# Offset convolution of a deformable layer: even pixel rows multiplied once by two tiles' weights

## The diff under test

The weights' vertical shifts are stored in the order 1, 2, 0, so that shift 2 and shift 0 lie side by side. The even pair of image rows that lies between two tiles of a step is the lower neighbour (shift 2) of the tile above and the upper neighbour (shift 0) of its own tile. It is now loaded once and multiplied by both sets of weights, 162 columns, into the neighbouring sums of both tiles. The first and the last even pair of a step serve one tile each, 81 columns, and so does the odd pair (shift 1) of every tile.

```diff
-                    for x, t in mine[0:2] if part == 1 else mine[2:]:
-                        for dy in range(3):
+                    for x in range(2) if part == 1 else range(2, many + 1):
+
+                        if x <= many:
+                            lo, hi = max(x - 1, 0), min(x + 1, many)
                             for k in range(KC):
-                                ins = pe.matmul(psum[:, 5, x * NV:(x + 1) * NV], uta[:, k, (2 * t + dy) * W:(2 * t + dy) * W + P], woff_sb[:, k, dy, :],
-                                                start=dy == 0 and k == 0, stop=dy == 2 and k == KC - 1)
-                    if part == (3 if len(mine) > 2 else 1):
+                                ins = pe.matmul(psum[:, 5, lo * NV:hi * NV], uta[:, k, 2 * (t0 + x) * W:2 * (t0 + x) * W + P],
+                                                woff_sb[:, k, 2 if x == 0 else 1:2 if x == many else 3, :].rearrange("p d m -> p (d m)"),
+                                                start=x == 0 and k == 0, stop=x == many and k == KC - 1, skip_group_check=True)
+                        if x < many:
+                            for k in range(KC):
+                                pe.matmul(psum[:, 5, x * NV:(x + 1) * NV], uta[:, k, (2 * (t0 + x) + 1) * W:(2 * (t0 + x) + 1) * W + P], woff_sb[:, k, 0, :],
+                                          start=False, stop=False, skip_group_check=True)
+                    if part == (3 if many > 2 else 1):
                         ins.then_inc(a_vert, 1)
...
-    woff = np.ascontiguousarray(ok.transpose(3, 2, 0, 1, 4))
+    woff = np.ascontiguousarray(ok.transpose(3, 2, 0, 1, 4)[:, :, (1, 2, 0)])
```

More of the change, by code:

```diff
@@ L860, in stage_one @@
                     b, j = divmod(m, A_STEPS)
-                    mine = list(enumerate(a_tiles(m)))
+                    t0, many = a_tiles(m)[0], len(a_tiles(m))
                     if m == 0:
```

## The computation

```python
x = x + _dcnv2(_ln_c(x), kernel, bias, offset_kernel, offset_bias)
t = _to_tokens(x)
t = t + _moe(_ln_t(t), router_w, w1, b1, w2, b2)      # 8 experts, top 2

def _dcnv2(x, kernel, bias, offset_kernel, offset_bias):
    off = conv3x3_same(x, offset_kernel) + offset_bias    # 27 values per pixel
    oyox, mask = off[..., :18], sigmoid(off[..., 18:])
    # 9 taps: bilinear samples of the padded image at base + tap + offset, times mask
    ...
    return einsum('bhwc,cf->bhwf', map_all, kernel) + bias
```

## The kernel as it stood

| what | value |
|---|---|
| time, median of 3 (lowest to highest) | 2689.9 us (2680.3 to 2690.55) |
| profiled execution, its own time | 2674.32 us |
| its span | 2672.5 us |
| TensorE busy over the span | 2366.2 us (89%) |
| VectorE / GpSimd / ScalarE busy | 71% / 69% / 59% |
| the products that change (L870), TensorE busy | 192.8 us, 1536 instructions |
| their first and last start | 20.5 and 540.4 us |
| of them before 100 us | 377 instructions, 56.1 us |

### Its profile

How to read it: one execution, slowest core, us unless ns; L and a number is a source line. 1 busy time by engine, 2 the same in 40 slices (tenths; PEclk the granted TensorE clock), 3 DMA queues, 4 the chain that set the end, 5 groups by cost and what they waited for, 6 DMA issues and landing times. The chain is left out here.

```text
span 2672.5 us, 48542 instructions
## 1 busy us (share of the span) xinstructions
PE 2366.2 (89%) x14600; PEld 2114.5 (79%) x14600; DVE 1898.9 (71%) x5467; ACT 1565.8 (59%) x3767; POOL 1850.9 (69%) x1735
## 2 busy tenths in 40 slices
PE   7899999968998998989998998899898987899592
PEld 7799898857987887878787887788787876798491
DVE  3689889767776778668876878677867786675012
ACT  3555555435655666567655665566665664677383
POOL 1555666877667777777777777777777777764534
PEclk9899999989999999999999999999999999999796
DMA  8999999989989999999999999999999998995464
GB/s 253 330 396 400 405 388 357 320 318 343 363 287 333 361 336 329 330 343 372 342 331 333 365 354 329 335 370 344 334 345 344 345 342 287 333 352 187 139 184 127
DMA packets 367759, 867.49 MB, mean 325 GB/s; under 512 B 49033, under 2 KB 177289, under 8 KB 367249
## 3 DMA queue, kind: packets, MB, share of 16 engines
q0 software_dynamic: 190464, 671.20, 69.0%
q1 hardware_dynamic: 175776, 191.60, 21.2%
q10 hardware_dynamic: 1264, 1.59, 0.2%
HBM read 723.38 MB, written 140.85 MB: 323 GB/s over the span
## 5 line engine op out<-in xcount | busy, mean ns | idle before, releaser
L822 DVE SCALAR_TENSOR_TENSOR arena<-arena,plan_st 128x256 f32<-128x256 f32 x3456 | 1413.3, 478 | 430.6 <-ACT arena L529 426.7
L435 POOL DMA_INDIRECT arena<-corner_table,plan_st x1152 | 1241.0, 1077 | 457.2 <-issue 255.9
L896 PE MATMUL psum<-wc_sb,bt 128*128 128x256 f32 x4608 | 1139.2, 391 | 159.0 <-ACT bt L534 158.2
L896 PEld LDWEIGHTS psum<-wc_sb,bt 128*128 128x128 f32 x4608 | 858.2, 194 | 291.8 <-ACT bt L534 189.2
L529 ACT ACTIVATE arena<-arena,plan_st 128x256 f32<-128x256 f32 x1152 | 562.1, 506 | 658.3 <-DMA arena<-corner_table,plan_st 649.3
L980 PE MATMUL psum<-ident,arena 128*128 128x128 f32 x2304 | 353.7, 277 | 20.7 <-DVE arena L822 20.6
L466 POOL DMA_INDIRECT yg<-ysort,pos x256 | 258.8, 1011 | 149.5 <-issue 71.8
L980 PEld LDWEIGHTS psum<-ident,arena 128*128 128x128 f32 x2304 | 293.3, 144 | 86.8 <-DVE arena L822 27.8
L452 POOL DMA_INDIRECT usort<-arena,pos x256 | 277.9, 1086 | 109.5 <-issue 77.6
L534 ACT ACTIVATE bt<-psum 128x512 f32<-128x512 f32 x576 | 334.5, 581 | 14.3 <-PE psum L980 13.3
L940 PE MATMUL psum<-experts,tile_buf 128*128 x1280 | 323.9, 380 | 0.0
(11 more groups left out here) (102 smaller groups left out, 1424.5 us busy)
## 6 DMA issues: line engine op xcount, KB each, us to landing
xin<-usort SPq DMA_DIRECT2D x160, 256.0 KB
ysort<-tile_buf SPq DMA_DIRECT2D x160, 256.0 KB
arena<-in_x SPq DMA_DIRECT2D x64, 512.0 KB, 10.9
corner_table<-arena SPq DMA_DIRECT2D x128, 256.0 KB, 7.6
arena<-corner_table,plan_st POOLq DMA_INDIRECT x1152, 6.9
out<-acc SPq DMA_DIRECT2D x128, 128.0 KB, 5.4
usort<-xin SPq DMA_DIRECT2D x40, 256.0 KB
experts<-in_wblk SPq DMA_DIRECT2D x1, 4108.0 KB, 16.5
```

The source lines that it names most:

```text
L435: pool.indirect_dma_start(ring[r], None, tables[s // BLOCKS], bass.IndirectOffsetOnAxis(ap=plan_st[:, v // HU, CORNERS, v % HU:v % HU + 1] ...
L822: dve.scalar_tensor_tensor(out=dst, in0=ring[(2 * slot + t) % RING][:, q * C:(q + 1) * C], scalar=plan_st[:, v // HU, q, v % HU:v % HU + 1 ...
L896: ins = pe.matmul(psum[:, h, t * C:(t + 1) * C], bt[:, q % 2, n:n + P], wc_sb[:, w:w + C], start=False, stop=k9 == TAPS - 1 and k == KC - ...
```

## A guess before measuring

TensorE was taken to set the pace from 300 to 500 us, with full DMA engines limiting 100 to 400 us. Lead 4 plus slots 7 and 5 gave 16 us less: 2674 us, 8 times in 10 between 2660 and 2687.

## On the chip

Change in run time: -0.8%.

| what | before | after |
|---|---|---|
| time, median (lowest to highest) | 2689.45 us (2680.3 to 2690.77, 7 runs) | 2665.38 us (2659.79 to 2673.2, 7 runs) |
| ratio, 95% interval | | 0.992 (0.9901 to 0.994) |
| span of the profiled execution | 2672.5 us | 2665.1 us |
| first gather of the sampling starts | 85.9 us | 70.1 us |
| last product in question starts | 540.4 us | 521.0 us |

The medians differ by 24 us; the ratio puts the gain at 0.8% (0.6 to 1.0%, that is 16 to 27 us).

What follows compares the result with a forecast made beforehand.

Steps and rivals of the forecast that it cites:

- Lead 4 us: In the lead, some 8 us of TensorE saved, 4 counted because TensorE also waits for normalized pixels (72% busy).
- Slots 12 us: In the slots: 7 of 17 us saved count before 400 us, 5 of some 9 from there on.
- The transfers bound it from 100 to 400 us: From 100 to 400 us, full DMA engines (399 GB/s) let the stretch shrink 3%, about 9 us, before transfers bound it.
- The price of a wide product: In stage one on TensorE, a 162-column instruction costs about 0.156 us, between 0.123 (128 columns) and 0.247 (256).
- the sum of the savings: Stage one's products on TensorE fall from 192.8 us to 158 us, 35 us less: 8 in the lead, 27 in the slots.
- The count: Stage one's 1536 TensorE instructions become 368 wide and 800 narrow.
- The feared way: Gathers issued sooner collide with stage one's table writes and zero fills; ends near 2705 us; slower by over 0.5%: 0.04.

Runs made afterwards that it cites:

- the warmed kernel: The kernel before, with eight products of 512 columns on a tile of ones put ahead of TensorE's first transposes: 2680.79 us, ratio 0.9994.

## Looking back

### Why the prediction held, and where its sum was wrong

**The main cause.** The gain comes from the lead (the first image's stage one, ahead of the first sampling slot), where the first slot ends 16.1 us earlier, and about 10 of these 16 us, by an estimate, from TensorE's clock. With the new products in the lead alone the kernel took 2662.66 us against 2683.12 us (ratio 0.992, 0.9896 to 0.9945), within the intervals the whole of what the change gives (0.992); with them in the slots alone it took 2681.3 us (0.9993, 0.9977 to 1.0009). Counted by the trace's instructions, two to a float32 product, a product in the lead took 0.221 us until 50 us before the change and 0.119 us afterwards; with the change the clock is up at 25.2 us. When the old form was kept with all its products, and a third of those in the lead only widened from 81 to 162 columns, the clock rose at 27.3 us and the kernel was 11 us faster (0.9959, 0.994 to 0.9978), though it did more work.

**The forecast of 2674 us, 16 us less, faster.** The measured 2665.4 us lies in the range of 2660 to 2687 us, and the direction holds. That the sum came so near was luck: the lead gave four times its 4 us, and the slots no part of their 12 us that could be measured.

**"Lead 4 us" was mis-sized, and the clock was not in it.** It measured 16.1 us at the end of the first slot. Three steps failed. The forecast had no term for an earlier clock, which is worth about 10 us. It took one mean price for a product, 192.8/1536 = 0.126 us, over the whole kernel, though 56.1 us for 377 products before 100 us is 0.149 us; the mean hid two prices, 0.221 and 0.119 us. And it halved the 8 us of TensorE's time saved in the lead, because TensorE, 72% busy over the first 100 us, also waited for pixels; but it was busy 67.8 of the 70 us from 20 to 90 us, and its idle time lay ahead of that and behind it. So the fewer products gave some 6 us of these 8 (a step at the higher clock takes 6.22 us instead of 7.25 us, over some eight steps, less in the short first ones).

**"Slots 12 us" failed.** It rested on TensorE being 97 to 99% busy there, read as setting the pace. With the new form in the slots alone, 108 slots took 435.1 us instead of 435.3 us. TensorE's busy time fell by 13 us, not by the 27 us forecast, and its wait for ScalarE's copies rose by 12 us; ScalarE waited 22 us less for TensorE and 16 us more for gathers. TensorE was the busiest engine there, and less work on it did not shorten the time.

**"The transfers bound it from 100 to 400 us" failed as well.** The forecast let this stretch shrink by some 9 us before the full DMA engines would bound it. The rate was 399 GB/s before and after, which looks like a limit. But with 5.2 MB of fills taken out of these slots the 72 slots from slot 36 to slot 108 became only 1.9 us shorter (292.7 against 294.6 us, within the scatter of the traces) where 8 to 13 us had been expected. What does set the slots' pace stays open. A loop of gather, ScalarE, VectorE and TensorE is a guess; VectorE was busy 383 to 386 us of 434 us in the four traces looked at, but no run here took work from it.

**The price of a wide product held, the sum of the savings did not.** 162 columns were put at 0.156 us between the rows for 128 and 256 columns; at the higher clock four of them and the next product's start lie 0.56 us apart (25.44 to 26.00 us), 0.14 us each. The count held exactly: 368 instructions fewer on TensorE. But its busy time over the kernel fell by 24 us, where 35 us were counted.

**The feared way did happen in part.** The prediction feared that gathers issued sooner would collide with writes and fills, give TensorE gaps and a lower clock, and end near 2705 us. TensorE did get gaps in the slots, and with the new form there its mean clock over 434 us fell from 0.98 to 0.96 or 0.97, but the time did not rise. Whether the slots would have gained with the clock held up is not tested.

### What to carry to other kernels

Price an instruction by the stretch in which the change acts: a mean over the kernel mixes clock levels, and two prices of one shape in the rows (here 0.221 and 0.119 us) are worth more than a count of instructions. Read a busy share in short windows before a saving is cut down for waits: 72% over 100 us was 67.8 of 70 us where the products ran. That an engine is 97% busy does not show that it sets the pace; putting the change into one stage at a time does, and here showed that the slots gave nothing. The 16 us gained ahead of the first slot were still there 144 slots later (19.4 us).

### What the runs showed of the hardware

- **A busy TensorE at the lower clock.** With transposes and 81-column float32 products TensorE was busy 10.00 of 10 us from 20 to 50 us and stayed at 1.2 GHz until 49.8, 49.8 and 52.1 us in the three traces with the old form in the lead. In the five traces with 162-column products among them it was at 2.4 GHz from 24.0, 25.1, 25.2, 25.8 and 27.3 us. The late rises followed the first products of 108 columns (L855, at 49.02, 48.89 and 49.08 us) by 0.8 to 3.0 us; whether these brought them is not tested. The Trainium skill, page "TensorE: Matmul & The Clock Gate", Part 1, says that the throttled clock is the default and that activity releases it; these traces agree, and they add that here 29 us of being busy by the profile went by before the release.
- **The clock was lost again in a pause.** During the eight products of 512 columns, ahead of the old form, the clock was up at 5.4 us; they ended at 10.48 us, a wait of 5.03 us for the first pixels followed, and the clock was recorded at half from 15.7 us.
- **The clock column before its first record.** For the kernel before the windows show a granted clock of 1.00 from 20 to 50 us, where products took 0.221 us each; the first record starts at 49.8 us. In the warmed kernel, which has records from 5.4 us on, the same products at the same rate (24 in 5.25 us) stand beside 0.50. The same page of the Trainium skill says under "Seeing it yourself" that clock events of a trace are not to be trusted without a second look; here the durations gave it.
